# Offset convolution from stacked rows in column tiles, with three gather buffers and a softmax maximum read from PSUM

**Profiler page.** The page is one execution under the profiler, slowest core; times in us unless marked ns, Lnnn a source line. Parts: engine busy times, 40 slices in busy tenths (PEclk is TensorE's granted clock), DMA queues, the critical chain, the costliest instruction groups (busy, mean ns, idle before and its releaser), DMA issues.

```text
span 6810.3 us, 154383 instructions
## 1 busy us (share of the span) xinstructions
PE 4694.4 (69%) x62060; PEld 2603.1 (38%) x62061; DVE 4301.5 (63%) x5672; ACT 2602.5 (38%) x4591; POOL 4391.9 (64%) x4258
## 2 busy tenths in 40 slices
PE   2344368887888788878887888788888888882100
PEld 2232234444444444444444444444444444442000
DVE  3545467777777777777777777777777773442221
ACT  1111134444444444444444444444444443441001
POOL 2777777777777777777777777777777760000530
PEclk8555579997999799978997998789989987886555
DMA  3122122212221222122212221212221110004127
GB/s 106 28 56 59 33 58 61 63 37 62 60 60 40 64 59 60 41 65 54 60 45 65 54 60 45 65 48 60 51 52 36 36 33 24 6 7 165 53 64 225
DMA packets 339324, 394.85 MB, mean 58 GB/s; under 512 B 78296, under 2 KB 213848, under 8 KB 337240
## 3 DMA queue, kind: packets, MB, share of 16 engines
q1 hardware_dynamic: 202968, 241.20, 11.8%
q0 software_dynamic: 135680, 143.93, 9.3%
HBM read 231.15 MB, written 152.11 MB: 56 GB/s over the span
## 4 chain that ended last, share of the span: by engine, by line
PE 39%; POOL 17%; DVE 16%; issue 10%; DVEq 6%; DMA 5%; ACT 5%; PEldq 1%; SPq 1%; ACTq 0%; PEld 0%; POOLq 0%
POOL big L561 15%; PE ps L1395 11%; PE ps L1406 7%; PE ps L1415 5%; PE ps L1429 4%; PE ps L1302 3%; PE ps L1333 2%; POOL big L582 2%; DVEq L993 2%; ACT big L711 2%; PE ps L1381 2%; DVE big L1020 2%; ACT big L692 2%; DVE big L992 2%; DVE big L986 1%
## 5 line engine op out<-in xcount | busy, mean ns | idle before, releaser
L561 POOL DMA_INDIRECT big<-kv_table,big x4096 | 4242.1, 1036 | 1354.2 <-issue 1244.0
L1395 PE MATMUL ps<-big,cst 32*64 32x256 f32 x18432 | 968.6, 430 | 294.7 <-ACT big L692 137.0
L1020 DVE TENSOR_TENSOR big<-big,ps 128x512 f32<-128x512 f32 x1152 | 722.9, 683 | 663.8 <-PE ps L1395 660.1
L692 ACT ACTIVATE big<-ps 128x512 f32<-128x512 f32 x1152 | 605.1, 597 | 1083.6 <-PE ps L1395 1079.9
L1395 PEld LDWEIGHTS ps<-big,cst 32*64 32x64 f32 x18432 | 515.3, 146 | 868.0 <-issue 812.6
L1406 PE MATMUL ps<-big,wgt 128*128 128x512 f32 x1152 | 719.2, 715 | 1.6 <-issue 1.6
L644 ACT ACTIVATE big<-big 128x1024 f32<-128x1024 f32 x256 | 270.6, 1057 | 909.0 <-DVE big L986 908.9
L1415 PE MATMUL ps<-big,wgt 128*128 128x512 f32 x1152 | 539.9, 616 | 31.8 <-DVE gm L862 22.3
L956 DVE TENSOR_TENSOR big<-big 128x1024 f32<-128x1024 f32 x256 | 314.0, 1227 | 349.8 <-DMA big<-kv_table,big 329.9
L1429 PE MATMUL ps<-big 64*32 64x144 f32 x16384 | 400.0, 332 | 119.5 <-DVE big L1029 70.1
L1343 PE MATMUL ps<-cst,big 128*128 128x128 f32 x2048 | 327.0, 312 | 217.4 <-ACT big L644 217.2
(11 more groups left out here) (151 smaller groups left out, 6503.8 us busy)
## 6 DMA issues: line engine op xcount, KB each, us to landing
kv_table<-big SPq DMA_DIRECT2D x64, 1024.0 KB, 6.7
big<-kv_table,big POOLq DMA_INDIRECT x4096
big<-x SPq DMA_DIRECT2D x128, 256.0 KB
xn_dram<-big SPq DMA_DIRECT2D x8, 2112.0 KB
y_dram<-big SPq DMA_DIRECT2D x65, 256.0 KB, 2.0
x_dram<-big SPq DMA_DIRECT2D x64, 256.0 KB
big<-y_dram SPq DMA_DIRECT2D x32, 512.0 KB, 4.2
big<-x_dram SPq DMA_DIRECT2D x32, 512.0 KB, 5.5
```

Of the source, the lines that this page charges most:

```text
L561: pool.indirect_dma_start(gat[:, n % GB, s, :], None, kv_entries[m % 2], bass.IndirectOffsetOnAxis(ap=idx[:, j * NS + s:j * NS + s + 1], a ...
L692: act.activation(wide[:, r], ps[:, bank["wide", e * KG + r], :], ACT.Copy).then_inc(wide_ev, 1)
L1020: dve.tensor_tensor(samp.rearrange("p (b m k) s -> p m b k s", b=NB, m=KG)[:, r, b:b + 2, k], wide[:, r].rearrange("p (b s) -> p b s", b=2 ...
L1395: ins = pe.matmul(ps[a * 64:(a + 1) * 64, bank[name, e * KG + r], b * NQ * PP:(b + 1) * NQ * PP] .rearrange("p (q s) -> p q s", s=PP), c(n ...
```

**Old kernel.**

| | before |
|---|---|
| median of 3 runs | 6803.15 us (6801.35 to 6818.03) |
| profiled execution | 6812.08 us, span 6810.3 us |
| PE busy | 4694.4 us (69%) |
| PE weight loads busy | 2603.1 us (38%) |
| DVE busy | 4301.5 us (63%) |
| ACT busy | 2602.5 us (38%) |
| POOL busy | 4391.9 us (64%) |
| mean granted TensorE clock | 0.817 of full speed |
| chain that ended last | PE 39%, POOL 17%, DVE 16%, issue 10% |

**Task.**

```python
x = x + L0(_gn(x))      # attention in 8 x 8 windows, keys and values sampled at learned places
x = x + L1(_gn(x))      # deformable 3 x 3 convolution, batch norm, relu

# L0, per image, 4 heads of 8 channels, 256 windows
k_sel, v_sel = _grid_sample_zeros(k, grid), _grid_sample_zeros(v, grid)   # 4 corners each
dots = einsum('wnqd,wnkd->wnqk', q, kw) * SCALE + bias
out = einsum('wnqk,wnkd->wnqd', softmax(dots, axis=-1), vw)

# L1
off = conv_general_dilated(x, w_off, (1, 1), ((1, 1), (1, 1))) + b_off    # the offset convolution:
o1, o2, m = split(off, 3, axis=1)                                         # 32 -> 27 channels, 3 x 3
val = bilinear samples of x at 9 moved places per pixel, times sigmoid(m)
y = einsum('bckhw,ock->bohw', val, w) + b
```

**Patch.** In quads 1 to 7 the 9 taps become 12 products. SyncE copies, for each vertical tap ky, the 32 channels of the rows of one unit from a padded copy of the image in DRAM to partitions 32 ky to 32 ky + 31 of a new tile `stk`, strip after strip; 96 partitions then hold the three rows that a pixel needs. For each horizontal tap and strip, one product of a 96 x 32 weight writes the 32 partitions of its strip. The products stand at the ends of steps 1 and 4. The DRAM copy `xn_dram` gets a zero row above and below. The edge quad keeps the old form. To make room, `GB` goes from 4 to 3 and small tiles move into `big`. The scores of the attention stay in PSUM for the bias and the maximum, and only the difference is written to SBUF.

```diff
-GB = 4
+GB = 3
...
-        xn_dram = nc.dram_tensor("xn_dram", (B, C, H * PADW), F32).ap()
+        xn_dram = nc.dram_tensor("xn_dram", (B, C, (H + 2) * PADW), F32).ap()
...
+            def rows_of(m, i):
+
+                for ky in range(3):
+                    sp.dma_start(stk[ky * C:(ky + 1) * C],
+                                 bass.AP(xn_dram.tensor, xn_dram[m, 0, (i * TS + ky) * PADW:].offset,
+                                         [[(H + 2) * PADW, C], [SR * PADW, NB], [1, TS * PADW]])).then_inc(rows_in, 16)
...
                     if unit:
                         y_out(m - 2, NU - 1, n)
+                    if rows:
+                        sp.wait_ge(xn_stored, 16 * m)
+                        if m > 1:
+                            sp.wait_ge(cof_mm, (m - 1) * NU)
+                        rows_of(m - 1, 1)
                     return
...
                     table_out(m + 1, (q - 2) * 2)
+                if rows and q + 1 < NU:
+                    sp.wait_ge(cof_mm, n + 2)
+                    rows_of(m - 1, q + 1)
+                if tabs:
                     table_out(m + 1, (q - 2) * 2 + 1)
                 if unit:
                     y_out(m - 1, q - 1, n)
...
             for u in range(GB):
-                pool.wait_ge(gathered[u], 16 * NS * B * NWS // GB)
+                pool.wait_ge(gathered[u], 16 * NS * len(range(u, B * NWS, GB)))
...
                 dve.wait_ge(dots_mm, n + 1)
-                dve.tensor_tensor(s_sb[:, :, :].rearrange("p (b h) q -> p b (h q)", b=NB),
-                                  ps[:, SB0:SB0 + 2, :].rearrange("p a (b k) -> p (a b) k", b=2),
-                                  w("rel").unsqueeze(1).broadcast_to([P, NB, HEADS * QK]), ALU.add)
-                dve.drain()
-                dve.tensor_reduce(mx[:, :], s_sb[:, :, :], AX_X, ALU.max)
-                dve.drain()
-                dve.tensor_tensor(s_sb[:, :, :], s_sb[:, :, :], mx[:, :].unsqueeze(2).broadcast_to([P, NS, QK]),
+                banks = ps[:, SB0:SB0 + 2, :].rearrange("p a (b k) -> p (a b) k", b=2)
+                heads = ps[:, SB0:SB0 + 2, :].rearrange("p a (n q) -> p (a n) q", q=QK)
+                dve.tensor_tensor(banks, banks, w("rel").unsqueeze(1).broadcast_to([P, NB, HEADS * QK]), ALU.add)
+                dve.drain()
+                dve.tensor_reduce(mx[:, :], heads, AX_X, ALU.max)
+                dve.drain()
+                dve.tensor_tensor(s_sb[:, :, :], heads, mx[:, :].unsqueeze(2).broadcast_to([P, NS, QK]),
                                   ALU.subtract).then_inc(s_ready, 1)
...
+                def offset_taps(kx):
+
+                    for s in range(NB):
+                        ins = pe.matmul(ps[s * CO:(s + 1) * CO, ACC, :].rearrange("p (t r q) -> p r t q", r=TS, q=TS),
+                                        w("wo3")[0:3 * C, kx * CO:(kx + 1) * CO],
+                                        stk[0:3 * C].rearrange("p (s r w) -> p s r w", s=NB, r=TS)
+                                        [:, s, :, kx + 1:kx + 1 + W].rearrange("p r (t q) -> p r t q", q=TS),
+                                        start=(kx == 0), stop=(kx == 2))
+                    if kx == 2:
+                        ins.then_inc(cof_mm, 1)
...
-                taps = {1: 0, 2: 2, 3: 4, 4: 6, 5: 8}
+                taps = {1: range(0, 2), 4: range(2, 3)}
...
                         spread(k, 0)
-                        if k == 1 and not edge and attn and (mid or q >= 2):
-                            pe.wait_ge(proj_ready, m * NU + (q - 1))
-                            pe.sem_inc(pe_turn, 1)
-                        if not edge and k in taps:
-                            offset_tap(taps[k])
...
                         spread(k, 1)
-                        if not edge and k in taps and k < 5:
-                            offset_tap(taps[k] + 1)
...
                         sums(j)
+                    if unit and not edge and k in taps:
+                        if k == 1 and attn and q >= 2:
+                            pe.wait_ge(proj_ready, m * NU + (q - 1))
+                            pe.sem_inc(pe_turn, 1)
+                        if k == 1:
+                            pe.wait_ge(rows_in, 48 * ((m - 1) * (NU - 1) + q))
+                            pe.sem_inc(pe_turn, 1)
+                        for i in taps[k]:
+                            offset_taps(i)
```

More of the change, by code:

```diff
@@ L72 @@
 WEIGHT = {"wq": 2 * 2 * C, "wkv": NB * HEADS * KV, "kvb": NB * HEADS * KV, "wos": NB * 4 * HEADS, "osb": 4 * HEADS, "qb": 2,
-          "pb": 1, "wp": P, "rel": HEADS * QK, "wof": K2 * P, "bof": 1, "bom": 1, "wcb": K2 * P, "cb": 1, "gam": 1,
+          "pb": 1, "wp": P, "rel": HEADS * QK, "wof": K2 * P, "wo3": 3 * CO, "bof": 1, "bom": 1, "wcb": K2 * P, "cb": 1, "gam": 1,
           "bet": 1}
@@ L130, in program @@
         xn_g = xn_dram.rearrange("(g b) c e -> g (b c) e", g=G)
+        xn_rows = slice(PADW, (H + 1) * PADW)
         st_g = st_dram.rearrange("(g b) c s k -> g (b c) (s k)", g=G)
@@ L141, in program @@
                 "prep": NS * TC * 2 * KV + 2 * TC * P, "r2": 64, "act": 64, "xre": CH,
-                "samp": NBK * NQ * PP, "hv": K2 * UN, "patch": NQ * P, "wide": KG * CH, "tiles": 2 * 4 * P, "y": UN}
+                "samp": NBK * NQ * PP, "hv": K2 * UN, "patch": NQ * P, "wide": KG * CH, "tiles": 2 * 4 * P, "y": UN, "stk": NB * TS * PADW}
         at, total = spans(size)
@@ L160, in program @@
         tab = prep[:, 0:NS * TC * 2 * KV]
-        tab0 = [part(name)[:, k * 2048:(k + 1) * 2048] for name, n in (("samp", 4), ("hv", 2), ("gat", 2)) for k in range(n)]
+        tab0 = [big[:, at[name][0] + k * 2048:at[name][0] + (k + 1) * 2048]
+                for name, n in (("samp", 4), ("hv", 2), ("wide", 1), ("gat", 1)) for k in range(n)]
         xst = prep[:, NS * TC * 2 * KV:].rearrange("p (r x k) -> p r x k", r=2, x=TC)
@@ L177, in program @@
         tiles = part("tiles").rearrange("p (u k) -> p u k", u=2)
-        y_sb = part("y")
+        y_sb, stk = part("y"), part("stk")
         fpad = big[:, 0:PADW * PADW].rearrange("p (h w) -> p h w", w=PADW)
@@ L202, in program @@
         o1 = big[:, f4 + FB * 1024:f4 + 2 * FB * 1024].rearrange("p (u k) -> p u k", u=FB)
+        f5 = f4 + 2 * FB * 1024
+        flags = big[:, f5:f5 + (NB + 1) * B * NU].rearrange("p (s n) -> p s n", s=NB + 1)
+        f6 = f5 + (NB + 1) * B * NU
+        is_far = big[:, f6:f6 + 3 * NUF].rearrange("p (a n) -> p a n", a=3)
+        far_of = big[:, f6 + 3 * NUF:f6 + (3 + G) * NUF].rearrange("p (g n) -> p g n", g=G)
         cst = sb("cst", [P, NCONST])
@@ L225, in program @@
         outside = sb("outside", [P, B * NU])
-        is_far = sb("is_far", [P, 3, NUF])
-        flags = sb("flags", [P, NB + 1, B * NU])
-        far_of = sb("far_of", [P, G, NUF])
         far_rank = sb("far_rank", [P, NUF + 1], I32)
@@ L253, in program @@
         pad_in, halo_in, xn_stored = sem("pad_in"), sem("halo_in"), sem("xn_stored")
+        edges_stored, rows_in = sem("edges_stored"), sem("rows_in")
         cof_mm, off_ev, pos_ready = sem("cof_mm"), sem("off_ev"), sem("pos_ready")
@@ L441, in quad @@
                         sp.wait_ge(pad_in, m)
+                        if m == 1:
+                            sp.wait_ge(edges_stored, 64)
                         sp.dma_start(pad[C:P, 0:2, 2:W + 2], pad[0:3 * C, SR:SR + 2, 2:W + 2]).then_inc(halo_in, 16)
@@ L447, in quad @@
                     if rows:
-                        sp.dma_start(strips(xn_dram[m - 1]),
+                        sp.dma_start(strips(xn_dram[m - 1, :, xn_rows]),
                                      pad[:, 2:SR + 2].rearrange("p r q -> p (r q)")).then_inc(xn_stored, 16)
@@ L472, in _ @@
             load(0)
+            sp.wait_ge(zero_ready, 1)
+            for g in range(G):
+                for row in (0, H + 1):
+                    sp.dma_start(xn_g[g, :, row * PADW:(row + 1) * PADW], pad[:, 0]).then_inc(edges_stored, 16)
             offsets_out(0)
@@ L501, in load_pad @@
                 def load_pad():
-                    sp.dma_start(fpad[:, 2:H + 2].rearrange("p r q -> p (r q)"), xn_g[g]).then_inc(fpad_in[g], 16)
+                    sp.dma_start(fpad[:, 2:H + 2].rearrange("p r q -> p (r q)"), xn_g[g, :, xn_rows]).then_inc(fpad_in[g], 16)
                     sp.wait_ge(fpad_in[g], 16)
@@ L950, in column, with corner_sums @@
                                   ALU.add).then_inc(tab_ready, 1)
-            def corner_sums(n, u, j, first=False):
-                dve.wait_ge(gathered[u], n // GB * (16 * NS) + 16 * NS if isinstance(n, int) else j[1])
+            def corner_sums(n, first=False):
+                u, j = n % GB, n % NWS
+                dve.wait_ge(gathered[u], (n // GB + 1) * (16 * NS))
                 gv = gat[:, u].rearrange("p n (k f) -> p (n k) f", f=KV)
-                dve.tensor_tensor(gv, gv, w4[:, bass.ds(j[0] * (NS * 4), NS * 4)].unsqueeze(2)
+                dve.tensor_tensor(gv, gv, w4[:, j * (NS * 4):(j + 1) * (NS * 4)].unsqueeze(2)
```

(11 more changed lines are left out.)

**Predicted.** GpSimd's gathers, 1.34 us each, were taken as the bound, with TensorE the chain only after the last gather. There seven quads save 6 us each: 6803 - 42 = 6761 us, range 6728 to 6797.

**After the run.** New time over old: 1.0233, so slower.

The changed kernel takes 6967.06 us (median of 4 runs, 6939.8 to 6985.68) against 6802.97 us before (4 runs): a ratio of 1.0233, 95% interval 1.0195 to 1.0271. It is 164 us slower; 6761 us, 42 us faster, was predicted.

A forecast was written before the change was run, and what follows sets the result against it.

The forecast's parts named there:

- GpSimd's gathers bound the kernel, whatever TensorE does: Gathers from 108.2 to 5597.4 us: 4096 at 1.34 us each set the pace, and their end stays where it is.
- So what TensorE saves in images 1 to 7 is hidden: Images 1 to 7: products saved shorten work that keeps step with the gathers; TensorE and VectorE wait for data instead.
- 1.4 us a quad back: Last image's quads without attention: part of the 7.4 us saving returned, as taps filled time while VectorE empties PSUM.
- The column tiles overlap, 2.6 us for twelve products: New products: column tiles of 32 overlap, so 12 of 512 columns take 6 x 0.44 = 2.6 us, or 3 with slack.
- 42 us gained after attention has ended, in seven quads: After the last gather, TensorE is the chain: seven changed quads save 6 us each, 42 us, all on the path.
- Three buffers, the row copies and the PSUM scores cost nothing on the path: Three buffers leave enough lead; late row DMAs stall some us, hidden except in the last image; PSUM maximum off the path.
- The way to a slower kernel that the prediction named: Image starts: three buffers and stacked-row stall block GpSimd some 12 us an image, 84 against 42 us: 6845 us; slower 0.06.

**Why the prediction was wrong, and where it was right.**

**The main cause.** The nine full-array taps of the kernel before stood in gaps where TensorE waits for ScalarE and VectorE to empty PSUM banks of the spread products (the products that spread the interpolation weights of the deformable convolution, in groups of 24 records): a tap of 1.18 us in a gap that stays 1.26 us long without it. In such a gap taking a tap out frees next to nothing. The twelve column-tiled products that replace them take 2.6 us a quad, but were put at the ends of steps, where nothing hides them, and the emptied gaps lower TensorE's clock. The place, with what it does to the clock, is the larger part: with the same twelve products inside the gaps of steps 3 to 5 the kernel took 6811.1 us at a granted clock of 0.84 between 1100 and 5400 us, against 6967.1 us at 0.82. Three measured steps lead from the old time to the new. With the old products put back alone the kernel took 6808.9 us, at a granted clock of 0.89 between 1100 and 5400 us. With the twelve products at the end of step 4 and eight of the old taps still computed in the gaps, for nothing, it took 6930.2 us at 0.89: 121 us for twelve products where nothing hides them. With these eight taken away it took 6955.3 us at 0.82: 25 us more for less work, the fall of the clock net of the time that the taps had cost. The changed kernel took 6967.1 us.

**"GpSimd's gathers bound the kernel, whatever TensorE does": wrong for most of the time, and the step that failed first.** The prediction took GpSimd for the bound in images 1 to 7 from its own row: 4096 gathers one after the other, 1.34 us apart on average, with 4.0 us of waits for a buffer. That says GpSimd never had to wait; it doesn't say that anybody waited for GpSimd. The other side was there to be read: between 1100 and 5400 us VectorE waited only 6.8 us for gathered data in the kernel before (the last number of the row),

```profile
L956 DVE TENSOR_TENSOR big<-big 128x1024 f32<-128x1024 f32 x200 | 245.1, 1226 | 25.0 <-DMA big<-kv_table,big 6.8
```

and five images in a row took 689 to 697 us each by the starts of an instruction that VectorE runs once per quad, against 688 us for 512 gathers (3200 GpSimd instructions in these 4300 us, 1.344 us each). The loop was the slower by up to 1%, and four buffers took up the difference. Two engines with nearly the same rate and a deep buffer between them hide which one leads. The test: with the old products and the scores in PSUM a gather took 995 instead of 1036 ns, 166 us less in all, and the kernel's time did not move (ratio 1.0005). Between 1100 and 5400 us that kernel's VectorE waited for no gather, while its GpSimd waited 194.2 us in all for buffers. At the start the prediction's bound did hold: in the kernel before the chain that ended last runs through gathers up to 1607 us, and before 1100 us VectorE waited 323.0 us for them. It holds for none of the 4000 us after that.

**"So what TensorE saves in images 1 to 7 is hidden": wrong, a loss put at nothing.** Up to the point where the attention stops, the loop took 211.8 us longer. The prediction held that less work on TensorE can't cost time there. It did see that the old taps fill waits for PSUM banks, and gave 1.4 us a quad back for it, but only in the seven quads without attention; for the 49 quads with attention it asked neither that nor where in the chain the new products go.

**The column tiles overlap, 2.6 us for twelve products: right.** Eight took 1.73 us on the chain, so twelve take 2.6 us by that rate. The Trainium skill, TensorE: Matmul & The Clock Gate, section "Part 3: Packing small matmuls — row/col tiling", says that products that use few of the array's columns run at the same time when each lands in a column group of its own. This trace agrees, with eight such products in 1.73 us where one full-array tap took 1.09 to 1.19 us.

**42 us gained after attention has ended, in seven quads: right.** The last eight quads, seven of them changed, went from 432.0 to 392.5 us, 39.5 less. There seven banks serve the spread products, the gaps are small, and a removed tap is time gained.

**Three buffers, the row copies and the PSUM scores cost nothing on the path: right for their sum,** shown by the kernel that keeps all three and takes 6808.9 us. No kernel tests them one by one, and 17 us that their kernel gained in the first 1000 us were lost again later. The way to a slower kernel that the prediction named, GpSimd blocked by three buffers and late rows, is not the one that came. After the change GpSimd did wait 376.3 us for buffers, but as a follower: after 1100 us VectorE waited for none of its gathers, and freed the buffers later because the loop was slower.

**What the clock costs.** The granted clock fell after a stretch of low activity of TensorE: 1.53 us busy in 4 us, then 0.57 on average in the next 4 us of the changed kernel. The Trainium skill, TensorE: Matmul & The Clock Gate, section "HAM oscillation — how this bites in real kernels", tells of kernels that lose time because waits between products send the array back to the low clock. By that rule the emptied gaps would cost more than their own length, and the traces agree, with 0.89 before and 0.82 after between 1100 and 5400 us. The test of cause is the pair with the new products inside the gaps of steps 3 to 5: four discarded full-array products in steps 1 and 2 raised the clock from 0.84 to 0.87 and cut the time from 6811.1 to 6756.3 us. How much of the 164 us the clock alone holds stays open, since no kernel here holds it fixed while it takes only the taps away; the 25 and 55 us are net of what the fillers cost.

**What stays open.** The new products in the gaps of steps 1 to 3 took 6869.7 us, in those of steps 3 to 5 6811.1 us. A wait of 32.0 us for copied rows, absent in the second, is part of that; the rest has no shown cause.

**What to carry to other kernels.**

Before a product is made cheaper, look at what stands beside it in the chain: if it fills a wait for PSUM banks, its removal frees only what it took beyond that wait, and its replacement has to go into the same gap (here 6967.1 us outside the gaps, 6811.1 us inside them, same products). An engine without waits is the bound only where others wait for it, so read both sides of the buffer, stage by stage (here 323.0 us of waits for gathers before 1100 us, 6.8 us in the 4300 us after). And where waits lower TensorE's clock, work removed can cost time: compare the granted clock of the same stretch, and the mean duration of products that the change does not touch.

**What the runs showed of the hardware that was not expected.**

Discarded full-array products made a kernel faster: with eight more a quad (about 9.2 us of work) it took 25 us less, with four more a quad in another kernel (about 4.6 us) 55 us less. The gain came only where attention leaves gaps; in the eight quads without attention the fillers cost 58.2 and 14.1 us.

With an operand of VectorE moved from SBUF to PSUM, GpSimd's gathers were shorter, 1036 to 995 ns on average. In the kernel before, a gather that overlapped the subtraction with two SBUF inputs was stretched (start us, us, engine, line; the GpSimd row, then the VectorE row):

```profile
3245.40 1.56 POOL L561 DMA_INDIRECT big<-kv_table,big  x1 [0.30 <-issue]
```

```profile
3244.92 1.23 DVE L986 TENSOR_TENSOR big<-big,mx 128x1024 f32<-128x1024 f32 x1
```

In the kernel with the old products and the scores in PSUM, one that starts inside the same subtraction has the usual length:

```profile
3161.52 0.95 POOL L589 DMA_INDIRECT big<-kv_table,big  x1 [0.30 <-issue]
```

```profile
3161.10 1.23 DVE L1015 TENSOR_TENSOR big<-ps,mx 128x1024 f32<-128x1024 f32 x1
```

These are no single cases: of the gathers that start inside this subtraction, 207 of 265 last over 1 us before, and 10 of 241 with the scores in PSUM. Beside the VectorE multiplication that has two SBUF inputs in both kernels (L956 before, L985 then) it stays at 197 of 261 and 195 of 239.

The Trainium skill, SBUF — State Buffer, section "Who interferes with whom", calls the read and write ports that VectorE and GpSimd share an exclusive lock, which a VectorE instruction with two SBUF inputs contends for with a GpSimd instruction that reads SBUF. The pieces and the counts agree with it, if a gather counts as an instruction that reads SBUF, which no run here shows. The 166 us gained in gathers brought the once-per-quad instruction of VectorE 17 us forward at about 1000 us, where gathers are still on the path, and the total stayed.
